# Two blocks of attention on eight cores: six of eight tiles of each image transposed by DMA instead of four

**Profiler page.** One profiled execution on the slowest core, in us unless ns is written; L12 is line 12 of the kernel. 1 busy time (PEld: TensorE's weight loads), 2 busy tenths in 40 slices (PEclk: granted clock), 3 DMA queues, 4 the chain that ended last, 5 costly groups with the idle time before them and its releaser, 6 DMA issues.

```text
span 284.6 us, 3945 instructions; the slowest of 8 cores (273.3 to 284.6 us)
## 1 busy us (share of the span) xinstructions
PE 269.9 (95%) x1305; PEld 228.3 (80%) x1305; DVE 215.7 (76%) x407; ACT 187.5 (66%) x306; POOL 141.5 (50%) x147
## 2 busy tenths in 40 slices
PE   7999999988889999999999999999999999994994
PEld 7888788856678888888888888888888888883883
DVE  2899978676987888787878777867886777866664
ACT  1469674758784688567876688747885679556240
POOL 3553264396683476806874176915766075400200
PEclk9999999999998888888888888888888888998699
DMA  6600056951589336991598616992379615896310
GB/s 172 197 3 0 18 178 165 245 80 46 196 182 207 75 111 170 237 148 37 200 157 166 127 60 204 232 161 45 123 246 250 125 37 196 183 231 129 130 55 37
DMA packets 69588, 39.58 MB, mean 139 GB/s; under 512 B 59456, under 2 KB 64576, under 8 KB 69568
## 3 DMA queue, kind: packets, MB, share of 16 engines
q1 hardware_dynamic: 69568, 39.34, 58.1%
HBM read 6.82 MB, written 17.83 MB: 87 GB/s over the span
## 4 chain that ended last, share of the span: by engine, by line
PE 78%; DVE 9%; issue 4%; SPq 4%; ACT 2%; DMA 1%; POOL 1%; ACTq 0%; DVEq 0%; POOLq 0%
PE ps_out L930 10%; PE ps_out L932 10%; PE ps_out L931 10%; PE ps_trans L1036 10%; PE ps_scores L1014 8%; PE ps_scores L1015 8%; PE ps_scores L1017 8%; DVE ps_scores L1298 4%; PE ps_front L975 4%; SPq L527 3%; PE ps_scores L903 2%; DMA probs<-planes 1%; PE ps_scores L1036 1%; ACT probs L836 1%; PE ps_front L932 1%
## 5 line engine op out<-in xcount | busy, mean ns | idle before, releaser
L1298 DVE CUSTOM_DVE_ANT_0 ps_scores<-ps_scores,row_term 128x1024 f32<-128x1024 f32 x62 | 76.2, 1230 | 24.0 <-PE ps_scores L1017 23.0
L836 ACT ACTIVATE probs<-ps_scores,neg_max 128x1024 f32<-128x1024 f32 x62 | 69.4, 1119 | 24.5 <-DVE neg_max L1298 24.1
L636 POOL COPY halves<-probs 128x2048 uint16<-128x2048 uint16 (+1 forms) x35 | 53.7, 1554 | 30.1 <-ACT probs L836 30.1
L803 ACT ACTIVATE probs_t_high<-ps_trans 128x512 fp32r<-128x512 f32 x66 | 36.0, 596 | 39.2 <-PE ps_trans L1036 37.9
L930 PE MATMUL ps_out<-probs_t_high,v_high 128*128 128x512 f32 x124 | 56.0, 452 | 4.7 <-DVE scaled L1353 4.1
L1014 PE MATMUL ps_scores<-hn_s_high,g_high 128*128 128x512 f32 x122 | 53.3, 437 | 0.0
L932 PE MATMUL ps_out<-probs_t_high,v_low 128*128 128x512 f32 x124 | 52.5, 423 | 0.0
L931 PE MATMUL ps_out<-probs_t_low,v_high 128*128 128x512 f32 x124 | 52.5, 423 | 0.0
L1015 PE MATMUL ps_scores<-hn_s_low,g_high 128*128 128x512 f32 x122 | 51.1, 419 | 0.0
L1323 DVE TENSOR_TENSOR probs_t_low<-ps_trans,probs_t_high 128x512 fp32r<-128x512 f32 x66 | 42.4, 683 | 2.2 <-ACT probs_t_high L803 2.2
L1017 PE MATMUL ps_scores<-hn_s_high,g_low 128*128 128x512 f32 x122 | 40.7, 417 | 0.0
(11 more groups left out here) (160 smaller groups left out, 359.9 us busy)
## 6 DMA issues: line engine op xcount, KB each, us to landing
planes<-halves SPq DMA_DIRECT2D x21, 512.0 KB, 4.9
scale<-inverses SPq DMA_DIRECT2D x8, 512.0 KB
planes<-halves SPq DMA_DIRECT2D x14, 256.0 KB, 3.9
image<-in_x SPq DMA_DIRECT2D x3, 512.0 KB, 7.8
out<-image SPq DMA_DIRECT2D x3, 512.0 KB, 6.7
inverses<-inv_rows SPq DMA_DIRECT2D x8, 128.0 KB
probs<-planes SPq DMA_TRANSPOSE x35, 5.4
image<-in_x SPq DMA_DIRECT2D x2, 256.0 KB, 2.8
```

Of the source, the lines that this page charges most:

```text
L636: pool.tensor_copy(halves[n % PLANES][:, :, keys], probs[b % 2][:, tile, keys].bitcast(U16) .rearrange("p (k h) -> p h k", h=2)).then_inc( ...
L803: act.activation(turned(b, quarter)[HIGH][:, part], trans_banks(b, quarter)[:, part], ACT.Copy) \
L836: act.activation(probs[parity][:, tile, :], scores_banks(a, tile)[:, :], ACT.Exp, scale=-1.0, bias=neg_max[parity][:, tile:tile + 1], accu ...
L1298: dve.tensor_tensor_reduce(out=banks[:, :], in0=banks[:, :], in1=row_term[parity][:, tile:tile + 1].broadcast_to([P, N]), scale=-1.0, scal ...
```

**Starting point.**

- time before, median of 3 runs: 286.45 us (286.16 to 288.1)
- the profiled execution's own time: 286.31 us
- its span on the slowest core (core 5): 284.6 us
- spans of the eight cores: 273.3 to 284.6 us
- granted clock, cores 0, 1, 4, 5: 0.883 to 0.893
- granted clock, cores 2, 3, 6, 7: 0.988 to 0.994
- busy: TensorE, VectorE, ScalarE, GpSimd: 269.9, 215.7, 187.5, 141.5 us
- DMA queue of the transfers: 39.34 MB, 58.1% of 16 engines

**Task.**

```python
hn = group_norm(x, gamma, beta)                 # x: 32 images, 128 channels, 1024 pixels
q, k, v = (W @ hn + b for W, b in ((Wq, bq), (Wk, bk), (Wv, bv)))
attn = softmax(einsum('bci,bcj->bij', q, k) * 128 ** -0.5, axis=-1)    # 1024 x 1024 for each image
x = x + Wo @ einsum('bcj,bij->bci', v, attn) + bo
```

**Change tried.** From image 1 on, tiles 0, 1, 2 and 4, 5, 6 are moved by DMA, and TensorE transposes tile 3 for quarters 0 to 3 and tile 7 for quarters 4 to 7, two 128x128 transposes for each quarter. These take turns on two banks of `ps_trans`. ScalarE makes the high part of a quarter with two instructions (768 columns from `probs`, 256 from PSUM). Its copy of moved quarters into PSUM is gone: the low part of the moved columns is taken from `probs` in SBUF, by GpSimd in quarters 1, 3, 5, 7 and by VectorE in quarters 0, 2, 4, 6. The last moved tile is no longer sent in two parts. GpSimd's order within a step is rearranged. The last image used the banks of the scores and a third pair of buffers for its turned quarters; the buffers stay, the banks are no longer used.

```diff
-MOVED = TILES // 2
-
-BY_POOL = 0
+MOVED_OF_HALF = (3, 3)
+MOVED = sum(MOVED_OF_HALF)
+
+BY_POOL = (1, 3, 5, 7)
+MOVED_TILES = [4 * half + j for half in (0, 1) for j in range(MOVED_OF_HALF[half])]
...
+                for i, tile in enumerate(MOVED_TILES):
+                    write_halves(b, tile)
+                    if i == 2 and b >= IMAGES + 2:
+                        store(b - IMAGES - 2)
+                    if i:
+                        fetch_transposed(b, MOVED_TILES[i - 1])
+                fetch_transposed(b, MOVED_TILES[-1])
...
+                if after:
+                    group_squares(a + 1, after.block)
+                    group_variances(a + 1, after.block)
+                if a > 2:
+                    output(1, a - 2)
+                if after:
+                    reciprocal_of_scattered(a + 1)
+                halve_if(0)
+                low_moved(a - 1, 1)
+                halve_if(1)
+                low_moved(a - 1, 3)
+                halve_if(2)
+                if after:
+                    normalised(a + 1, after.source, 0)
+                    normalised(a + 1, after.source, 1)
+                    low_hn(a + 1, 0)
+                halve_if(4)
+                low_moved(a - 1, 5)
+                if after:
+                    low_hn(a + 1, 1)
+                halve_if(5)
                 if now:
...
+                    output(0, a - 1)
+                low_moved(a - 1, 7)
+                halve_if(6)
+                if after and a + 1 < STEPS - 1:
+                    biased(a + 1)
...
-                if quarter == 0:
-                    act.wait_ge(moved_ready[b % 2], 16 * MOVED * (same_parity_before(b) + 1))
-                if quarter == 2:
-                    act.wait_ge(last_part_ready[b % 2], 16 * (same_parity_before(b) + 1))
-                act.activation(by_keys(turned(b, quarter)[HIGH][:, :]), moved_quarter(b, quarter), ACT.Copy) \
-                    .then_inc(trans_high, 2)
-                if b < STEPS - 1 and not low_by_pool(b, quarter):
-
-                    act.wait_ge(trans_emptied, emptied_through(b, quarter) - 2)
-                    act.activation(by_keys(ps_trans[:, :]), moved_quarter(b, quarter), ACT.Copy) \
-                        .then_inc(moved_copied, 1)
+                if quarter % 4 == 0:
+                    act.wait_ge(moved_ready[b % 2][quarter // 4],
+                                16 * moved_in(b, quarter // 4) * (same_parity_before(b) + 1))
+                act.activation(moved_part(b, quarter, turned(b, quarter)[HIGH][:, :]), moved_quarter(b, quarter),
+                               ACT.Copy).then_inc(trans_high, 1)
+
+            def high_others(b, quarter):
+
+                act.wait_ge(trans_filled, filled_through(b, quarter))
+                act.activation(other_part(b, quarter, turned(b, quarter)[HIGH][:, :]),
+                               by_keys(trans_bank(b, quarter)), ACT.Copy).then_inc(trans_high, 1)
...
+                half, of_keys = quarter // 4, quarter % 4
+                if of_keys == 0:
+                    pe.wait_ge(exp_done, TILES * b + 4 * half + 4)
+                if b == MOVED_FROM and quarter < 2:
+                    pe.wait_ge(trans_emptied, emptied_through(b - 1, TILES - 1))
+                else:
+                    pe.wait_ge(trans_emptied, bank_emptied(*((b, quarter - 2) if quarter > 1 else
+                                                             (b - 1, quarter + TILES - 2))))
+                bank_ = by_keys(trans_bank(b, quarter))
+                for k in range(2):
+                    key = (2 * of_keys + k) * P
+                    for j in range(moved_in(b, half), 4):
+                        mm = pe.transpose(bank_[:, k, j - moved_in(b, half), :],
+                                          probs[b % 2][:, 4 * half + j, key:key + P], identity[:, :])
+                mm.then_inc(trans_filled, 1)
...
             def low_probs(b, quarter):
-                if is_moved(b, quarter):
-                    low_moved(b, quarter)
+                if b >= MOVED_FROM:
+                    low_others(b, quarter)
+                    if not low_by_pool(b, quarter):
+                        low_moved(b, quarter)
```

More of the change, by code:

```diff
@@ L105, in product_in, with moved_in @@
     return a - 1, slot - 1
-def is_moved(b, quarter):
-    return b >= MOVED_FROM and quarter < TILES // 2
+MOVED_TILES = [4 * half + j for half in (0, 1) for j in range(MOVED_OF_HALF[half])]
+def moved_in(b, half):
+    return MOVED_OF_HALF[half] if b >= MOVED_FROM else 0
 def front_order():
@@ L239, in two_blocks @@
         halves_written = [sem(f"halves_written{i}") for i in range(PLANES)]
-        last_part_written = sem("last_part_written")
-        moved_ready = [sem(f"moved_ready{i}") for i in (0, 1)]
-        last_part_ready = [sem(f"last_part_ready{i}") for i in (0, 1)]
+        moved_ready = [[sem(f"moved_ready{i}_{half}") for half in (0, 1)] for i in (0, 1)]
         pool_low_ready = sem("pool_low_ready")
-        moved_copied = sem("moved_copied")
         pv_done = sem("pv_done")
@@ L372, in turn, with filled_through @@
             return TILES * b + quarter
-        def filled_before(b, quarter):
-            earlier = TILES * min(b, MOVED_FROM) + (TILES - MOVED) * max(b - MOVED_FROM, 0)
-            return earlier + quarter - (MOVED if b >= MOVED_FROM else 0)
+        def filled_through(b, quarter, i=1):
+            return 2 * turn(b, quarter) + i + 1 if b < MOVED_FROM else \
+                2 * turn(MOVED_FROM, 0) + turn(b - MOVED_FROM, quarter) + 1
         def moved_tile(b, tile):
[L382 to L392, removed]
+            return MOVED * (b - MOVED_FROM) + MOVED_TILES.index(tile)
         def first(m):
@@ L412, in pipeline, with trans_bank @@
                 step(a, a % 2, *around[a - 1:a + 2])
-        def trans_banks(b, quarter):
-            return [*ps_scores, ps_trans][(quarter - TILES // 2) % 3] if b == STEPS - 1 else ps_trans
+        def trans_bank(b, quarter, i=0):
+            bank_ = i if b < MOVED_FROM else quarter % 2
+            width = HALF if b < MOVED_FROM else 2 * P * (4 - moved_in(b, quarter // 4))
+            return ps_trans[:, bank_ * HALF:bank_ * HALF + width]
         def made_before(a, slot):
@@ L435, in low_by_pool, with quarters_through, bank_emptied, pool_lows_through @@
         def low_by_pool(b, quarter):
-            return is_moved(b, quarter) and quarter == BY_POOL and b < STEPS - 1
+            return b >= MOVED_FROM and quarter in BY_POOL
+        def quarters_through(b, quarter):
+            return [(c, q) for c in range(b + 1) for q in range(TILES) if c < b or q <= quarter]
         def emptied_through(b, quarter):
[L442 to L447, removed]
+            return len([1 for c, q in quarters_through(b, quarter) for part in (0, 1)
+                        if part == 0 or not low_by_pool(c, q)])
+        def bank_emptied(b, quarter):
+            return emptied_through(b, quarter) - (0 if b < MOVED_FROM or low_by_pool(b, quarter) else 1)
+        def pool_lows_through(b, quarter):
+            return len([1 for c, q in quarters_through(b, quarter) if low_by_pool(c, q)])
         def same_parity_before(b):
             return len([c for c in range(MOVED_FROM, b) if c % 2 == b % 2])
-        def copied_through(b, quarter):
-            done = [(c, q) for c in range(MOVED_FROM, b + 1) for q in range(MOVED) if c < b or q <= quarter]
-            return len([1 for c, q in done if not low_by_pool(c, q)])
         def turned(b, quarter):
@@ L471, in moved_quarter @@
         def moved_quarter(b, quarter):
-            return probs[b % 2][:, 0:MOVED, 2 * quarter * P:(2 * quarter + 2) * P].rearrange("p t (k q) -> p k t q", k=2)
+            half, keys = quarter // 4, quarter % 4
+            return probs[b % 2][:, 4 * half:4 * half + moved_in(b, half), 2 * keys * P:(2 * keys + 2) * P] \
+                .rearrange("p t (k q) -> p k t q", k=2)
         def by_block(buffer):
@@ L479, in by_keys, with moved_part, other_part @@
         def by_keys(buffer):
-            return buffer.rearrange("p (k t q) -> p k t q", k=2, t=MOVED)
+            return buffer.rearrange("p (k t q) -> p k t q", k=2, q=P)
+        def moved_part(b, quarter, buffer):
+            return by_keys(buffer)[:, :, 0:moved_in(b, quarter // 4), :]
+        def other_part(b, quarter, buffer):
+            return by_keys(buffer)[:, :, moved_in(b, quarter // 4):4, :]
         images = x.rearrange("b c h w -> b c (h w)")
@@ L513, in write_halves, with fetch_transposed @@
                 n = moved_tile(b, tile)
[L514 to L529, removed]
+                sp.wait_ge(halves_ready, n + 1)
+                sp.dma_start(planes[n], halves[n % PLANES][:, :, :]).then_inc(halves_written[n % PLANES], 16)
+            def fetch_transposed(b, tile):
+                n, half = moved_tile(b, tile), tile // 4
+                sp.wait_ge(halves_written[n % PLANES], 16 * (n // PLANES + 1))
```

(112 more changed lines are left out.)

**Outcome.** Run time went up by 13.9%.

The changed kernel took 328.3 us, the median of 6 runs (324.65 to 330.7). The kernel before took 286.7 us beside it (286.16 to 288.1). The ratio is 1.1395, with a 95% interval of 1.1314 to 1.1476: 14% slower.

A forecast was written before the change was run, and what follows sets the result against it. The prediction took TensorE to set the pace until another engine or the DMA takes over: 286.45 - 16.0 (transposes) + 4 (products waiting on GpSimd) + 2 (last image) = 276.5 us, range 267 to 291 us.

The forecast's parts named there:

- TensorE sets the pace, so what it sheds is gained: On the core ending last, TensorE is busy throughout 180 to 250 us; removing 112 transposes of 143 ns saves 16.0 us.
- Transfers would take 29 us of a 32 us step: DMA for moved tiles: one and a half times 70.6% in 35 us, at burst rate 1.25, nearly full but inside a step.
- opposite case: Transfers can't exceed share 1.0, seven steps become 36 us, or products wait behind GpSimd: about 292 us; slower by over 1%: 0.26.
- GpSimd, 4 us of waiting products: GpSimd's in-order queue gains some 8 us, nearly 29 of a 32 us step; products waiting behind it cost 4 us over the run.
- The last image, 2 us: The last image has little to hide its sixth tile's transfer, whose transposing fetch takes 6.5 us to land: 2 us added.

**Why the prediction was wrong.**

The prediction was 276.5 us with a range of 267 to 291 us; the measured time is 328.3 us, 14% above the kernel before.

**Main cause.** Two more tiles for each image made SyncE's in-order queue of transfers the loop that sets the time: 37.9 us from image to image in place of 33.1 us. That queue waited 0.5 us for computing engines in 120 us, where it had waited 42.2 us in 140 us before. Of the 37.9 us the six transposing fetches held the queue for 19.6 us, and it waited about 10 us for writes to land before their fetches could be issued. With four moved tiles in place of six, and all else of the change kept, the kernel took 288.0 us, against 281.9 us for the kernel before on the same chip. The largest single part of the loop that could be taken out was the transfer that spreads the inverse row sums over 128 partitions (the scale transfer). It ran at a DMA share of 0.26, and the first write of the next image, issued behind it, landed after 10.26 us. Cut into four transfers of 32 rows each, with no byte less, it brought the kernel from 328 to 306.5 us. The same cut made in the kernel before was worth 7 us (280.4 to 273.5 us), so this transfer explains about 14 of the 42 us; with it cut in both kernels the change still costs 11%. The Trainium skill has this case in "DMA: Bandwidth & Descriptors", section "Rules for kernel authors": a leading broadcast of c copies, with c below 16, confines the DMA to at most c engines. Here c is 4, and the share of 0.26 agrees.

**TensorE sets the pace, so what it sheds is gained: true only until the queue took over.** The prediction read this from windows in which TensorE was busy throughout, which was right for the kernel before. After the change TensorE was idle for 5 to 9 us in each 40 us. The saving itself was too high as well. It was put at 16.0 us (112 transposes of 143 ns), but the transposes' busy time fell from 41.8 us (37.8 + 4.0) to 30.6 us, by 11.2 us. The 112 of the moved images cost 197 ns each (22.1 us), where 143 ns was the mean before. They stand alone in twos now, and a pair took 0.38 us; before they came eight in a row, and eight took 1.22 us.

**Transfers would take 29 us of a 32 us step: the step that failed.** It took 1.5 times the DMA share and divided it by the share of a burst, 1.25, which gives nearly 30 us. That is a rate for sixteen engines with work always at hand, and the time of the queue that issues the transfers was put at nothing. What counted was one queue's order: each fetch holds it (3.2 us in the median), a fetch waits until its write has landed, the scale transfer waits for the inverse rows (4.0 to 4.3 us), and the first write waits behind the scale transfer. The order gives 37.9 us. The prediction's own opposite case had 36 us for each image, nearly this, but for another reason (a DMA share that can't go over 1.0) and with a time of 292 us, which doesn't follow from it: seven steps of 36 us in place of 32 are 28 us more and not 6, about 314 us by its own figures and outside the range. The share was only 0.72 to 0.80, and the same bytes ran in 306.5 us with the scale transfer cut in four, and in 291.7 us with most of GpSimd's low parts left out as well. The whole difference is 41.8 us of span: 30.3 us had gathered by the last image's first write (265.47 against 235.15 us), and 11.5 us more came after it.

**GpSimd, 4 us of waiting products: not the bound at 328 us, but the next one.** Its added work was sized well: 67 us in all, 9.6 us for each image, against 8 us predicted. (The 21.3 us that the 8 us were added to belong to 35 us and not to a step of 32.) With 32 of 768 columns computed in its low parts, and the rest left out, the kernel took 327.8 us, so it cost nothing by itself. With the scale transfer cut in four the same edit was worth 13 us (ratio 1.087 to 1.042). One bound lay behind the other, and the second had no price until the first was gone.

**The last image, 2 us: too small.** 11.5 us were added after its first write. It goes through the same loop, with less computation beside it.

**What stays open.** With the scale transfer cut in four and most of GpSimd's low parts left out, the kernel is still at 291.7 us, against 280.4 us for the kernel before and 273.5 us for that kernel with its own scale transfer cut. Its queue waits 1.2 us for GpSimd, and its loop takes 32.9 us (110.63 to 176.48 us, two images), above the 30.9 us from image to image of the kernel before with its own scale transfer cut (134.37 to 165.25 us). That six tiles with their waits don't fit into the computing time is the likely reason, but no run isolates it. Its DMA share was 0.92 to 0.95 from 80 to 240 us, so that full DMA engines bound it at 291.7 us isn't excluded either; at 328 us they didn't.

**What to carry to other kernels.**

Before giving work to DMA, look at the waits of the issuing queue and not at the DMA share: add up its spare time (its waits for computing engines) for each stage, and compare the new transfers' serial cost with that. Here it was about 10 us for each image, and two more tiles used it up: the fetches held the queue 5.4 us longer for each image, and the waits for landing writes grew by 7 to 8 us. A low share behind an issued transfer, with a long landing time for the next one, points at an access pattern that uses few DMA engines; mend that pattern, since issuing the transfer from another queue only moved the delay here (330.7 us). And a null result from lightening one engine holds only while another bound lies above it.

**What the runs showed of the hardware.**

- A transfer of 512 KB that ran at a DMA share of 0.26 and 96 GB/s delayed others whether it stood ahead of them in their queue (a write landed after 10.26 us, others after 4.22 us) or came from ScalarE's queue (fetches landed after 12.3 us beside it and after 8.0 us in the median of that run, with a median of 6.2 us in the changed kernel).
- A transposing fetch of one tile (512 KB) held the issuing queue for 1.6 to 4.9 us, 3.2 us in the median, in the changed kernel; the plain write of the same tile held it for 0.56 us in the median.
- VectorE's subtraction of 768 columns with both inputs in SBUF took 0.95 us at its shortest and up to 2.55 us in the changed kernel. Its mean was 1.23 us there (GpSimd busy for 208.5 us), 1.41 us with the scale transfer cut in four (212.4 us), and 1.08 us with most of GpSimd's low parts left out (158.8 us), but 1.26 us with both edits (159.0 us), so GpSimd's busy time alone doesn't set it. "SBUF — State Buffer" of the Trainium skill, section "Who interferes with whom", has the port pair that VectorE and GpSimd share as the only contention among engines; no run here isolates it.
- TensorE's granted clock fell to 0.50, its lower level, from 201.5 to 204 us of the changed kernel, after it had been busy for 0.34 of 3.5 us. In these 2.5 us it ran 7 matmuls, against 28 in the 5 us from 210 us at a granted clock of 1.00. So that wait cost more than its own length.
